# A rebuilt first stage, 256-column causal masks, fewer filler products and another order at the end, in a two-layer attention and experts kernel

### What is the reference?

```python
# x: (8, 512, 128); 16 heads
def gated_attention(x):                      # dh = 64
    q, k, v = heads(x @ w_qkv.T)
    gate = soma_gate(q.mean(heads))          # layer norm, gelu, then sigmoid of the top 32 of 512 scores, the rest 0
    dots = q @ k.T * 64**-0.5 * gate[:, None] * gate[None, :]
    return softmax(dots) @ v @ w_out.T + b_out   # only 32 rows and columns differ from the mean

def experts_layer(x):                        # batches of 512 tokens
    x = x + causal_attention(rmsnorm(x, g1)) # 16 heads of 8, latent keys and values
    t = rmsnorm(x, g2)
    comb = softmax of the top 2 of 8 of (t @ gate_w)
    return x + sum_e comb[:, e] * (silu(t @ w1[e]) @ w2[e])   # 128 -> 256 -> 128

x = layernorm(x + gated_attention(x))
x = layernorm(x + experts_layer(x))
```

### What does the change do?

In the first stage the query weights come in two halves and X after the other weights; the gate's small loads move to ScalarE's queue; features of two pairs of batches run before the rest; the SR products (selh) move behind the score products, and eight unread products stand in their place; base is computed ahead of the queries; VectorE adds base to three batches and GpSimd to five; ten unread products fill the softmax. For batch 0 of the second stage xr comes from VectorE directly out of X, and the first ten score steps alternate between two pairs of banks. The mask product covers only the two diagonal blocks, behind the scores. 28 places of unread pairs are left of 49. The last trip's experts have a lead of 4 instead of 3 hidden products, its last expert is added on VectorE alone, and the last output copy is split between ScalarE and VectorE. Many places move by parts of a slot.

```diff
+            for k in range(2):
+                half = slice(INNER // 2 * k, INNER // 2 * k + INNER // 2)
+                sp.dma_start(WQKV[:, half], wqkvT[:, half]).then_inc(ld_wq[k], 16)
             for j in range(4):
                 sp.dma_start(XT[:, 2 * T * j:2 * T * (j + 1)], xT[:, 2 * T * j:2 * T * (j + 1)]).then_inc(ld_xT[j], 16)
-            sp.dma_start(X[:, :, :], x).then_inc(ld_x, 16)
...
+            sp.dma_start(X[:, :, :], x).then_inc(ld_x, 16)
...
             pool.wait_ge(base_in, 16)
-            for b in range(B):
+            pool.wait_ge(bdT_ready, 1)
+            for b in range(BY_DVE, B):
...
             last.then_inc(slotT_ps, 1)
-            for n in range(NH):
-                last = mm(bank[2 + n][:, :], selh[:, n, :], slot[:, :], start=True, stop=True)
-            last.then_inc(sr_ps, 1)
-
+            unread(8)
...
-            pe.wait_ge(xs_sb, 1)
-            pe.wait_ge(sr_sb, 1)
-            queries_keys(0, bank[0:4], range(4))
             pe.wait_ge(xs_sb, 2)
             mm(bank[5][0:B, 0:D], xm[:, :], Wvo[:, :], start=True, stop=False)
             mm(bank[5][0:B, 0:D], ones8[:, :], bout[:, :], start=False, stop=True).then_inc(base_ps, 1)
-
+            queries_keys(0, bank[0:4], range(4))
...
+WARM, IN_SOFTMAX, BY_DVE = 7, 10, 3
...
 UNREAD_AT = [
-    -11.2, -10.2, -9.2, -8.2, -7.2, -6.2, -5.2, -4.2, -3.2, -2.2, -1.2, -0.2, 0.8, 1.8, 2.8, 3.8, 4.8, 5.8, 6.8, 7.8,
-    8.8, 9.8, 10.8, 11.8, 12.8, 13.8, 14.8, 15.8, 16.8, 17.8, 18.8, 19.8, 20.8, 21.8, 22.8, 23.8, 24.8, 25.8, 26.8,
-    27.8, 28.8, 29.8, 30.8, 31.8, 32.8, 33.8, 34.8, 35.8, 37.8
+    -11.2, -10.2, -9.2, -8.2, -7.2, -6.2, -5.2, -4.2, -2.2, -1.2, -0.2, 1.8, 3.8, 5.8, 7.8, 9.8, 11.8, 13.8, 15.8,
+    17.8, 19.8, 22.8, 24.8, 26.8, 29.8, 31.8, 34.8, 37.8
 ]
...
-def expert_units():
+def expert_units(lead):
 
     units = []
     for e in range(NE):
-        upto = 2 * NE if e == NE - 2 else min(2 * NE, 2 * e + 3)
+        upto = 2 * NE if e == NE - 2 else min(2 * NE, 2 * e + lead)
         units += [("hidden", k) for k in range(sum(u[0] == "hidden" for u in units), upto)] + [("down", e)]
     return units
...
+UNITS = {"usual": (13, 1.0, 3), 6: (13, 1.0, 3), 7: (13, 1.0, 4)}
...
+        def scores_in(b, n):
+
+            return psW if b == 0 and n < AHEAD and n % 2 else psS
...
-                    if len(cs) == 1:
-                        wait(pe, "max_ready", SCORE_STEPS * u + i)
+                    wait(pe, "max_ready", scores_used(b, n))
                     for i, c in enumerate(cs):
                         keys = max(P * (c + 1), HALF)
                         for j in range(2):
                             row = R * (2 * p + j)
-                            last = mm(psS[:, j, HALF * i:HALF * i + keys],
-                                      qT[row:row + SHIFT, u % 2, P * c:P * c + P],
-                                      kT[row:row + SHIFT, g, 0:keys], start=(len(cs) == 1), stop=(c == 1),
-                                      tile_position=(row, 0))
-                    if len(cs) == 2:
-                        last.then_inc(s["s_ps"], 1)
+                            mm(scores_in(b, n)[:, j, HALF * i:HALF * i + keys], qT[row:row + SHIFT, u % 2, P * c:P * c + P],
+                               kT[row:row + SHIFT, g, 0:keys], start=(i == 0), stop=False, tile_position=(row, 0))
                 elif what == "mask":
-                    g, i = divmod(n, SCORE_STEPS)
-                    cs, p = SCORES[i]
-                    if len(cs) == 2:
-
-                        wait(pe, "max_ready", SCORE_STEPS * (NG * b + g) + i)
-                        for j in range(2):
-                            mm(psS[:, j, :], identb[:, :], maskb[:, :], start=True, stop=False)
-                    else:
-                        at = P * cs[0]
-                        for j in range(2):
-                            last = mm(psS[:, j, at:at + P], identb[:, :], maskb[:, 0:P], start=False, stop=True)
-                        last.then_inc(s["s_ps"], 1)
+                    cs, p = SCORES[n % SCORE_STEPS]
+                    for j in range(2):
+                        if len(cs) == 2:
+
+                            at = scores_in(b, n)[:, j, :].rearrange("p (k t) -> p k t", t=P)[:, ::C - 1, :]
+                            tri = maskb[:, 0:P].unsqueeze(1).broadcast_to([P, 2, P])
+                        else:
+                            at, tri = scores_in(b, n)[:, j, P * cs[0]:P * cs[0] + P], maskb[:, 0:P]
+                        last = mm(at, identb[:, :], tri, start=False, stop=True)
+                    last.then_inc(s["s_ps"], 1)
...
+                    if b == 0:
+                        own(V.tensor_tensor(both[:, :], rs1[:, 0, 0, :], rs1[:, 0, 1, :], ALU.mult))
+                        for c in range(C):
+                            last = V.tensor_scalar(xr[:, c, :], X[:, c, :], mv1[:, 0, c, 0:1], both[:, c:c + 1],
+                                                   ALU.subtract, ALU.mult)
+                        last.then_inc(s["xr_ready"], 1)
```

More of the change, by code:

```diff
@@ L38 @@
 BIG = -1e30
-ROUNDS_FROM = 5
+ROUNDS_FROM = 6
 class Chain:
@@ L107, in gated_attention @@
         iota32 = sb("iota32", [P, TOPK])
-        scores, gv, ones512, mask, pos, slot = (idle_q[0:B, T * i:T * i + T] for i in range(6))
-        cur = idle_q[0:B, 6 * T:8 * T].rearrange("b (i t) -> b i t", i=2)
+        scores, mask, pos, slot = (XT[0:B, T * i:T * i + T] for i in range(4, 8))
+        gv, ones = room[0:B, 6, :], room[:, 7, :]
+        cur = room[0:B, 2:4, :]
         top8 = sb("top8", [B, 8])
@@ L128, in gated_attention @@
         ld_xT = [sem(f"ld_xT{j}") for j in range(4)]
-        ld_wq = sem("ld_wq")
+        ld_wq = [sem(f"ld_wq{k}") for k in range(2)]
+        ones_ready, wc_only = sem("ones_ready"), sem("wc_only")
         zeroed, consts = sem("zeroed"), sem("consts")
         wc_ready, cb_ps = sem("wc_ready"), sem("cb_ps")
-        f_ps, f_sb, g_ps, g_used, std_ready, hpre, gelu, sc_ps = (
-            sem(n) for n in ("f_ps", "f_sb", "g_ps", "g_used", "std_ready", "hpre", "gelu", "sc_ps"))
+        f_ps, f_sb, v_done, g_ps, g_used, std_ready, hpre, gelu, sc_ps = (
+            sem(n) for n in ("f_ps", "f_sb", "v_done", "g_ps", "g_used", "std_ready", "hpre", "gelu", "sc_ps"))
         sc_sb, sig, slot_ready, slotT_ps, slotT_sb, sr_ps, sr_sb, gr_ready = (
@@ L247, in _ @@
             mm = nc.tensor.matmul
[L249 to L257, removed]
+            pe.wait_ge(ones_ready, 1)
+            for i in range(WARM):
+                mm(bank[7][:, 0:HALF], ones[:, 0:P], ones[:, 0:HALF], start=True, stop=True)
+            pe.wait_ge(wc_only, 1)
             def features(j):
@@ L267, in features, with rows_of, gate_rows @@
                 last.then_inc(f_ps, 1)
+            def rows_of(j):
+                return slice(2 * GH * j, 2 * GH * j + 2 * GH)
+            def gate_rows(j):
+                mm(bank[2][rows_of(j), :], w1g[:, :], Fc[:, j % 2, :], start=True, stop=True,
+                   tile_position=(0, 2 * GH * j)).then_inc(g_ps, 1)
             features(0)
+            features(1)
+            pe.wait_ge(consts, 1)
+            pe.wait_ge(wc_ready, 1)
             for j in range(B // 2):
-                if j + 1 < B // 2:
+                if j >= 1 and j + 1 < B // 2:
                     features(j + 1)
                 pe.wait_ge(f_sb, 2 * j + 2)
[L275 to L278, removed]
+                mm(bank[6][rows_of(j), :], ones64[:, :], sq[:, j % 2, :], start=True, stop=True,
+                   tile_position=(0, 2 * GH * j)).then_inc(v_done, 1)
+                if j:
+                    gate_rows(j - 1)
+            gate_rows(B // 2 - 1)
+            for j in range(B // 2):
+                last = mm(bank[7][rows_of(j), 0:1], w1raw[:, :], bcol[:, :], start=True, stop=True,
+                          tile_position=(0, 2 * GH * j))
+            last.then_inc(cb_ps, 1)
             pe.wait_ge(ld_w, 48)
@@ L365, in _ @@
                 last.then_inc(s_ps, 1)
-            values(0, bank[6:8])
-            other = [bank[k] for k in (2, 3, 4, 6)]
-            queries_keys(1, other, range(3))
+            for n in range(NH):
+                last = mm(bank[(4, 6)[n]][:, :], selh[:, n, :], slot[:, :], start=True, stop=True)
+            last.then_inc(sr_ps, 1)
+            pe.wait_ge(base_sb, 1)
+            values(0, (bank[7], bank[5]))
+            other = [bank[k] for k in (2, 3, 0, 1)]
+            queries_keys(1, other, range(2))
+            pe.wait_ge(s_shift, 1)
+            queries_keys(1, other, range(2, 4))
+            pe.wait_ge(qk1_sb, 1)
+            for i in range(IN_SOFTMAX):
+                mm(bank[2][:, :], keep["identb"][:, :], keep["maskb"][:, :], start=True, stop=True)
             pe.wait_ge(bdT_ready, 1)
             pe.wait_ge(v_sb, 2)
-            pe.wait_ge(base_sb, 1)
             for k in range(H):
@@ L380, in _ @@
             last.then_inc(o_ps, 1)
-            queries_keys(1, other, range(3, 4))
```

(128 more changed lines are left out.)

69 lines of the change are left out of this document (35 added, 34 removed).

### What does the profiler show before the change?

One profiled execution on the slowest core, in us unless ns is written; L12 is line 12 of the kernel. 1 busy time (PEld: TensorE's weight loads), 2 busy tenths in 40 slices (PEclk: granted clock), 3 DMA queues, 4 the chain that ended last, 5 costly groups with the idle time before them and its releaser, 6 DMA issues.

```text
span 743.9 us, 14004 instructions
## 1 busy us (share of the span) xinstructions
PE 676.1 (91%) x5398; PEld 434.7 (58%) x5398; DVE 487.2 (65%) x1024; ACT 424.8 (57%) x758; POOL 260.9 (35%) x327
## 2 busy tenths in 40 slices
PE   5798489899999999999999999999999999989784
PEld 1387344355546666666666666666666666656663
DVE  1634336774757777876777687778766866754743
ACT  2613334556666666766676667666757566573332
POOL 5055500221242326332532453343325332442423
PEclk9969779999999999999999999999999999999998
DMA  7500000000000000000000000000000000000000
GB/s 292 173 1 31 1 1 1 2 1 1 1 1 1 1 2 1 15 1 2 1 16 1 2 1 16 1 1 2 16 1 1 1 16 1 1 15 1 1 15 14
DMA packets 9780, 12.15 MB, mean 16 GB/s; under 512 B 1578, under 2 KB 8179, under 8 KB 9459
## 3 DMA queue, kind: packets, MB, share of 16 engines
q1 hardware_dynamic: 9714, 11.26, 4.5%
HBM read 9.16 MB, written 2.10 MB: 15 GB/s over the span
## 4 chain that ended last, share of the span: by engine, by line
PE 62%; DVE 15%; ACT 6%; issue 4%; POOL 2%; POOLq 0%; ACTq 0%; DVEq 0%
PE turn L914 13%; PE psV L972 9%; PE turn L907 8%; PE psW L960 7%; DVE negmax L1140 6%; PE turn L869 5%; PE turn L859 3%; PE psS L943 3%; DVE late L1199 3%; PE psS L947 3%; PE psS L930 2%; ACT prob L1067 2%; PE turn L877 2%; DVE late L1207 1%; ACT X L989 1%
## 5 line engine op out<-in xcount | busy, mean ns | idle before, releaser
L1067 ACT ACTIVATE prob<-psW 128x1024 f32<-128x1024 f32 (+1 forms) x192 | 182.8, 952 | 119.4 <-PE psW L960 117.4
L1140 DVE TENSOR_REDUCE negmax<-psS 128x2 f32<-128x256 f32 (+3 forms) x256 | 204.0, 817 | 44.9 <-PE psS L947 32.3
L791 POOL TENSOR_SCALAR_AFFINE_SELECT prob<-prob 128x512 f32<-128x512 f32 x128 | 80.0, 637 | 272.9 <-ACT prob L1067 272.9
L914 PE MATMUL turn<-wexp,late 128*128 128x128 f32 x1024 | 129.9, 281 | 7.5 <-DVE late L1199 7.5
L1199 DVE SCALAR_TENSOR_TENSOR late<-late,turn 128x512 f32<-128x512 f32 x128 | 87.5, 684 | 73.0 <-ACT late L1037 71.8
L914 PEld LDWEIGHTS turn<-wexp,late 128*128 128x128 f32 x1024 | 120.7, 194 | 15.3 <-issue 14.1
L1037 ACT ACTIVATE late<-turn 128x512 f32<-128x512 f32 x128 | 76.2, 596 | 43.7 <-PE turn L907 41.3
L960 PE MATMUL psW<-qT,kT 26*128 26x256 f32 (+2 forms) x512 | 92.3, 397 | 9.4 <-ACT prob L1067 9.3
L799 POOL TENSOR_TENSOR late<-late 128x512 f32<-128x512 f32 x64 | 81.8, 1278 | 52.2 <-DVE late L1207 52.2
L930 PE MATMUL psS<-kT,qT 24*128 24x256 f32 (+2 forms) x512 | 92.8, 399 | 2.8 <-DVE negmax L1140 2.4
L960 PEld LDWEIGHTS psW<-qT,kT 26*128 26x128 f32 x512 | 42.7, 182 | 87.3 <-issue 64.6
(11 more groups left out here) (243 smaller groups left out, 936.0 us busy)
## 6 DMA issues: line engine op xcount, KB each, us to landing
XT<-in_xT SPq DMA_DIRECT2D x4, 512.0 KB, 5.3
X<-in_x SPq DMA_DIRECT2D x1, 2048.0 KB, 11.1
out<-late SPq DMA_DIRECT2D x8, 256.0 KB, 2.2
WQKV<-in_wqkvT SPq DMA_DIRECT2D x1, 1024.0 KB
late<-in_w SPq DMA_DIRECT2D x1, 1024.0 KB, 5.4
WQKV<-in_wqkvT SPq DMA_DIRECT2D x1, 512.0 KB, 3.6
late<-in_woutT SPq DMA_DIRECT2D x1, 512.0 KB
base_all<-base_rows SPq DMA_DIRECT2D x1, 512.0 KB, 3.4
```

The costliest lines, as they stand in the source:

```text
L791: pool.affine_select(out=blk, in_=blk, compare_op=ALU.is_ge, fill=0.0, base=0, pattern=[[0, 4], [1, P]], channel_multiplier=-1).then_inc(s ...
L914: last = mm(into[:, D * c:D * c + D], hid[:, n % 2, k, P * c:P * c + P], wexp2[:, n, k, :], start=(k == 0), stop=(k == 1))
L1067: A(into, src, ACT.Exp).then_inc(s["exp_ready"], 1)
L1140: last = V.tensor_reduce(negmax[:, u % 2, c, 2 * p:2 * p + 2], psS[:, :, HALF * i:HALF * i + P * (c + 1)], AX, ALU.max, negate=True)
```

### What were the times without the change?

| what | before |
|---|---|
| median of 3 runs | 748.02 us (743.92 to 748.60) |
| profiled execution, its span | 745.57 us, 743.9 us |
| TensorE busy | 676.1 us, 91% of the span |
| VectorE, ScalarE, GpSimd busy | 487.2, 424.8, 260.9 us |
| Wc ready on VectorE; first gate product, held by the load of XT | 7.01 us; 9.11 us |
| gather of the chosen tokens, 64 products (L330) | 13.92 us from 41.48 us, granted clock 0.50 |
| GpSimd adds the mean's output to X (L242) | 10.70 us from 67.96 us, after 8.54 us of waiting for base_all |
| GpSimd's inverse root for the first batch (L755), then its xr, ScalarE's normalize and its copy xrT | 83.36, 86.40, 89.10, 90.75 us |
| first score step of trip 0 and the next two maxima of VectorE | 100.17, 100.64 and 102.80 us |
| TensorE's last expert product ends, last output copy begins | 734.58, 740.50 us |

### Did it help?

Faster: a run takes 6.2% less time than it did.

The changed kernel takes 701.0 us (median of 4 runs) against 747.04 us before. Three runs lie within 699.82 to 701.78; a fourth, at a granted clock of 0.948 against 0.974 to 0.976, took 718.47, is left out of the ratio and left no trace, so that whether its gather kept the clock is not known. The ratio is 0.9383, with a 95% interval of 0.9339 to 0.9427: 6.2% faster, 46 us. Forecast were 713 us and a gain of 35.

What follows compares the result with a forecast made beforehand. TensorE was taken to bound the trips. Mask 11, unread pairs 6, end 7 and first stage 11 (including xr and banks) sum to 35 us, so 713 us, with a range from 700 to 727.

Steps and rivals of the forecast that it cites:

- The mask: Mask of two blocks: 0.30 us to about 0.195 with 256 columns; 128 products save about 13.5 us, 11 counted.
- The order in the trips: Trips: no term for moved places; TensorE, busy 383.96 of 390 us between 250 and 640 us, bounds them.
- earlier loads (3): First stage: loads and features start some 3 us earlier.
- base (2): First stage: base and the shared addition bring perhaps 2 us.
- the gather: First stage: keeps its half clock (0.57 granted) in the likeliest case; at full clock another 6 us would go.
- no more work than those they replace: Ahead of the gather: the eight products put there add no work, one reason its half clock should stay.
- xr 3: Counted with the first stage: first xr without GpSimd, and normalize, save 3 us.
- banks 3: Counted with the first stage: the alternating score banks save 3 us.
- unread pairs 6: First trips: 21 of 49 unread pairs go; 6 us counted, since these trips also wait for other engines.
- upper bound of 16 us: Unread pairs: one product is busy 13.8/36 = 0.38 us, so the pairs removed hold up to 16 us.
- The end: Last experts: lead of four gives 5 us over six, about 3.45 an expert; fused sum and split copy 2.
- The danger that was named: First two trips: fewer unread products halve the clock, 45 us more, about 758 us; slower by over 1%: chance 0.02.

### Why the forecast had the direction right and the size too small

The kernel went from 747.04 to 701.0 us, ratio 0.9383 [0.9339, 0.9427]; forecast were 713 us, between 700 and 727. The largest part of the gain, 19.66 of 46 us, lies in the six middle trips, where TensorE is the bound, and has two causes that were measured apart: 8.4 us are mask columns (with the mask product over all 512 columns again the six trips took 414.69 us instead of 406.27), and 11.2 us are the order of the steps (with the old places in those trips they took 417.46).

- **The mask, forecast 11 us of a possible 13.5: right.** A product of 256 columns was expected at 0.195 us and measures 0.196, against 0.30 for 512. The wide mask put back alone cost 1.40 us in each middle trip, 11.2 us if all eight trips' products pay as much (an estimate); the whole kernel became 13.0 us slower, but part of that was a lower granted clock in that run. The Trainium skill (TensorE: Matmul & The Clock Gate, Back-to-back issue gap) gives N/2.4 + 2.5 ns as the isolated gap of a warm product of N columns, and says that it counts too much for long products in a stream. By it 256 columns less would be an estimated 107 ns, and the trace agrees with 105.
- **The order in the trips, forecast nothing: the step that failed.** The forecast took TensorE's 383.96 busy of 390 us as time that only fewer columns would give back, and gave the many moved places no term. But busy time is not fixed by columns: in one middle trip the eight qkv products went from 3.6 to 3.1 us busy and the query transposes from 5.2 to 4.9, and TensorE's idle time from 1.01 to 0.33. The old places alone cost 11.2 us over six trips, 1.9 a trip, with the qkv products at 3.4 us and 1.18 us idle. One of the waits that went is named by the trace: ScalarE waited 3.4 us in a trip for the queries' transposes before, 0.8 after, and 4.4 with only the group steps (keys, queries, shift, again, values) at their old places, which alone cost 5.1 us. How such a wait becomes TensorE's time is argued and not shown. The other 6.1 us belong to batch steps, selects and additions, by difference; which of them was not tried. The Trainium skill (TensorE: Matmul & The Clock Gate, Architectural detail) calls ScalarE's queue strict FIFO. The trace agrees so far as ScalarE stood idle in those waits for the queries.
- **The first stage up to its end, the first product of "apply": 5.2 us measured against some 5 forecast for earlier loads (3) and base (2), but for another reason, so that the agreement is luck.** The loads brought nothing that shows: the first gate product did start earlier (7.49 us against 9.11), but the top-32's slots were transposed at 39.71 us, no sooner than the 38.85 before (38.46 to 41.37 in the other runs with the same loads). The gate's small loads, issued on ScalarE's queue among the large ones, held VectorE for 4.78 us, so that the gate's scaled weights w1g were computed at 12.07 us instead of 6.93. Base and the shared addition were not run alone. What paid was the gather, which the forecast left at half clock, naming 6 us more if it were not: 64 products took 7.33 us at a granted clock of 1.00 instead of 13.92 at 0.50. The cause is the filler ahead of it. The forecast called the eight products "no more work than those they replace"; with two products of 8 rows in their place, as long and as busy, the gather fell to 0.59 of the clock and took 11.95 us, and the kernel 717.54, while in all six profiled runs with the eight it took 7.33. The whole gain of the first stage hangs on it, and more: with the two products the second stage began at 86.84 us (1.7 of them lost ahead of the gather), later than the 79.29 before.
- **The start of the second stage, from "apply" to the copy tTh of the first batch's tokens, forecast 12 us (xr 3, banks 3, unread pairs 6) and its share of the mask: 13.1 measured.** Of xr's 3 us 1.6 show: from apply to VectorE's first row maximum the time fell from 21.35 to 19.75 us. The qkv products did begin 3 us sooner after apply (9.09 against 12.08 us), but ScalarE then normalizes two batches (3.06 us from 88.77) ahead of its copy of the queries. (Before, GpSimd's xr for the first batch began at 88.01 us; 86.40, given for it ahead of the prediction, is the second batch's inverse root.) The banks gave 2.8, as forecast: with one pair of banks it took 17.64 instead of 14.80 us from the first maximum to the tenth, the last of the steps that alternate. The pairs are worth about 4 instead of 6: put back, they made the stretch 4.0 us longer at the same mean granted clock, 0.92. The forecast's upper bound of 16 us counted 0.38 us for each product of a pair, but the two overlap: before, those of two pairs start at 98.71, 98.93, 99.14 and 99.36 us. By this 0.43 us a pair the bound is 9, an estimate. The mask gives an estimated 2.8, by the price of the middle trips (1.40 us for 16 products) for the 32 that stand here. These make 11.2; the other 1.9 us were not isolated. The mean granted clock was 0.93 before and 0.92 after, so the clock does not explain them, though single runs with the same instructions differ by as much: the run with two products of 8 rows ahead of the gather took 3.8 us longer here, at 0.88.
- **The end, forecast 7 us: 7.8 measured.** The lead of 4 is worth 4.0 us (lead 3 put back: period of an expert 4.29 us instead of 3.18). The fused last sum and the split copy: 1.4, from the last product to the end 9.32 us before and 7.9 after. A further 1.5 us is one group of 16 down products that took 3.55 us at half clock before and 2.02 now; that much may be chance, since the changed end itself took 42.65 to 44.32 us in four other runs, at mean granted clocks of 0.90 to 0.96.
- **The danger that was named, a half clock through the first two trips, did not come.** By stretches of 20 and 40 us the granted clock was 0.96 to 1.00 from 120 to 200 us; it fell to 0.50 only in parts (0.67 from 115 to 125 us, 0.83 from 180 to 190; with the wide mask, in one run, 0.56 from 125 to 140).

### What carries over to other kernels?

A TensorE that is 98% busy can still be given time by order: compare the same products' busy time, and the waits of the other engines, between two versions of one trip, and give moved steps a term of their own with a range. Where the effect of a step is measured between two marks, the marks must enclose all of it: the second pair of banks showed 1.6 us up to the sixth score step and 2.8 up to the tenth. Where a stretch runs at half clock, ask what TensorE did before it, since two fillers of the same length left 4.6 us of difference in one gather. Compare a stretch between two runs only with its granted clock beside it. And a gain promised by earlier large loads has to be followed to the smallest load that the next step also waits for.

### What did the runs show of the hardware that was not expected?

- The 64 gather products kept TensorE busy for 13.92 of 13.92 us and the granted clock stayed at 0.50 through them (before); the same products ran at 1.00 behind eight bf16 products of 128 rows, in 7.33 us in each of six profiled runs. Two fp32 products of 8 rows in the same place, busy 1.95 of 2.04 us, were followed by 0.59.
- Small loads (4 KB of w1raw) took 5.9 us to land from ScalarE's queue while the large ones of the other queue moved, against 2.0 us when they stood on that queue ahead of them.
- The granted clock of the start varies between runs with the same instructions: 0.79 in one and 1.00 in another from 50 to 58 us, with the first apply 3.6 us later; over six runs it came at 72.89 to 77.65 us.
